# The bias of the last token stage as a product of a row of ones with the bias row

## The diff under test

In the last token stage GpSimd's addition of the bias (`bias_f`) and VectorE's wait for it are gone. Instead each group's ffn starts its bank with one more product: a row of 128 ones (`pair_ones`, one partition, float32) by the bias row (256 columns, float32, one partition). The six ffn products then add to the same bank. The middle stage keeps GpSimd's addition.

```diff
     else:
-        lag = dict(project=0, stat_f=0, rstd_f=0, norm_f=1, bias_f=2, turn_f=2, ffn=3)
+        lag = dict(project=0, stat_f=0, rstd_f=0, norm_f=1, turn_f=2, ffn=3)
...
                         dve.wait_ge(y_done, n + 1)
-                        if stage == "ffn":
+                        if stage == "ffn" and middle:
                             dve.wait_ge(bias_added, g + 1)
                         dve.tensor_tensor(X(g), y_bank[n % 2][:], X(g), ALU.add).then_inc(y_added, 1)
...
                             else:
+                                if last_phase:
+                                    pe.matmul(bank, w["pair_ones"][0:1, :], w["bias"][0:1, 1, :], start=True,
+                                              stop=False)
                                 for p, (c, x_half, w_half) in enumerate(PRODUCTS):
                                     last = pe.matmul(bank, xT["f"][:, g % 2, x_half, c, x * P:(x + 1) * P],
-                                                     w["ffn"][:, w_half, c, :], start=(p == 0),
+                                                     w["ffn"][:, w_half, c, :], start=(p == 0 and middle),
                                                      stop=(p == len(PRODUCTS) - 1))
```

## The computation

```python
x = x + attn_a(layernorm(x), w_qkv, w_proj, b_proj)   # 16 heads, window of 32 to each side
x = x + ffn(layernorm(x), CB, SCB, bias)
x = x + attn_b(layernorm(x), Wq, Wk, Wv, Wo)          # 16 heads, causal
x = x + ffn(layernorm(x), CB, SCB, bias)

def ffn(x, CB, SCB, bias):
    out = jnp.einsum('bsk,nk->bsn', x, CB)
    return out * (SCB * (1.0 / 127.0)) + bias
```

## Where the time went without the edit

| what | value |
|---|---|
| time, median of 3 runs | 523.9 us (522.96 to 524.03) |
| the profiled execution's own time | 523.79 us |
| its span, slowest core (core 4) | 522.0 us (cores 510.7 to 522.0) |
| TensorE busy | 428.7 us (82%) |
| VectorE busy | 344.0 us (66%) |
| ScalarE busy | 281.6 us (54%) |
| GpSimd busy | 137.0 us (26%) |
| first product of the last stage starts | 494.7 us |
| last addition of the last stage starts | 518.9 us |

### One profiled run, no edit

The page is one execution under the profiler, slowest core; times in us unless marked ns, Lnnn a source line. Parts: engine busy times, 40 slices in busy tenths (PEclk is TensorE's granted clock), DMA queues, the critical chain, the costliest instruction groups (busy, mean ns, idle before and its releaser), DMA issues. The chain is left out here.

```text
span 522.0 us, 14724 instructions; the slowest of 8 cores (510.7 to 522.0 us)
## 1 busy us (share of the span) xinstructions
PE 428.7 (82%) x5802; PEld 259.5 (50%) x5802; DVE 344.0 (66%) x809; ACT 281.6 (54%) x411; POOL 137.0 (26%) x299
## 2 busy tenths in 40 slices
PE   1659958959698755899997999999999999995766
PEld 0659923536455544799981333333334433432345
DVE  3625534626344025999748889999999999873065
ACT  3436531436444704655540345787777788886523
POOL 1312216222123134755200220223521010001065
PEclk9997965588879967999996559999999999999789
DMA  7788995752516323112655202314001000000011
GB/s 212 157 168 180 270 245 122 109 121 43 130 32 141 66 75 69 42 53 68 172 141 161 65 17 72 91 41 117 4 6 31 20 18 1 25 3 23 14 39 65
DMA packets 54301, 44.76 MB, mean 86 GB/s; under 512 B 13656, under 2 KB 48952, under 8 KB 54232
## 3 DMA queue, kind: packets, MB, share of 16 engines
q1 hardware_dynamic: 54232, 43.82, 35.5%
HBM read 26.95 MB, written 13.11 MB: 77 GB/s over the span
## 5 line engine op out<-in xcount | busy, mean ns | idle before, releaser
L1437 ACT ACTIVATE causal_probs<-causal_s_bank 128x1024 f32<-128x1024 f32 (+3 forms) x160 | 138.8, 895 | 42.2 <-PE causal_s_bank L1222 22.4
L1492 DVE TENSOR_REDUCE causal_part<-causal_m_bank 128x1 f32<-128x512 f32 x192 | 118.8, 683 | 9.3 <-PE causal_m_bank L1343 7.7
L1343 PE MATMUL causal_m_bank<-key_rows,query_rows 48*128 48x512 f16 (+1 forms) x320 | 105.6, 395 | 10.0 <-DVE causal_part L1492 4.5
L1222 PE MATMUL causal_s_bank<-query_rows,key_rows 52*128 52x256 f16 (+3 forms) x640 | 98.7, 267 | 1.0 <-DMA query_rows<-causal_top_rows 0.2
L1292 PE MATMUL causal_o_bank<-causal_probs,causal_V 128*17 128x256 f32 (+3 forms) x1280 | 93.5, 366 | 0.7 <-ACT o_sb L1413 0.6
L1482 DVE TENSOR_REDUCE window_part<-window_m_bank 128x4 f32<-128x512 f32 x64 | 41.2, 686 | 51.4 <-PE window_m_bank L1334 51.3
L1488 DVE CUSTOM_DVE_ANT_0 causal_junk<-causal_m_bank,masks 128x256 bf16<-128x256 f32 (+1 forms) x128 | 63.8, 552 | 6.9 <-PE causal_m_bank L1343 6.3
L1222 PEld LDWEIGHTS causal_s_bank<-query_rows,key_rows 52*128 52x128 f16 x640 | 36.8, 97 | 56.2 <-issue 28.2
L1343 PEld LDWEIGHTS causal_m_bank<-key_rows,query_rows 48*128 48x128 f16 x320 | 27.6, 95 | 42.2 <-DVE causal_part L1492 23.3
L1437 ACT ACTIVATE window_probs<-window_s_bank 128x1024 f32<-128x1024 f32 x32 | 31.7, 1013 | 13.0 <-PE window_s_bank L1259 13.0
L302 POOL TENSOR_TENSOR at<-at,inv 64x512 f32<-64x512 f32 (+1 forms) x10 | 16.9, 1695 | 81.6 <-DMA inv<-attn_inv 81.6
(11 more groups left out here) (160 smaller groups left out, 720.2 us busy)
## 6 DMA issues: line engine op xcount, KB each, us to landing
window_V<-values SPq DMA_DIRECT2D x8, 544.0 KB, 6.8
query_rows<-sided_q_parts SPq DMA_DIRECT2D x12, 192.0 KB, 5.1
key_rows<-sided_k_parts SPq DMA_DIRECT2D x12, 192.0 KB, 5.9
values<-first_v_rows SPq DMA_DIRECT2D x8, 272.0 KB, 7.3
values<-middle_v_rows SPq DMA_DIRECT2D x8, 272.0 KB, 2.8
causal_V<-values SPq DMA_DIRECT2D x8, 272.0 KB, 4.0
X<-in_x SPq DMA_DIRECT2D x8, 256.0 KB, 8.5
sided_q_parts<-first_parts SPq DMA_DIRECT2D x8, 256.0 KB, 7.1
```

The lines of the kernel that those rows point to most:

```text
L1222: last = pe.matmul(bank[:, off:GW], KA[rows, at, PAD + kb * P:PAD + (kb + 1) * P], QA[rows, at, PAD + g * GW + off:PAD + (g + 1) * GW], st ...
L1343: last = pe.matmul(bank_of("job", i + a)[:, h * n:(h + 1) * n], QA[rows, at + h, PAD + t * P:PAD + (t + 1) * P], KA[rows, at + h, PAD + c ...
L1437: act.activation(probs[:, u % PROBS, HE * half:HE * (half + 1), off:GW], s_bank[:, n_half % 2, :, off:GW], ACT.Exp, scale=exp_scale).then_ ...
L1492: ins = dve.tensor_reduce(part[:, j, t, c:c + 1], bank[:, 0:n], AX, ALU.max)
```

## Forecast, written ahead of the run

In the last 25 us TensorE's gapless loop, with GpSimd just behind, was taken to set the pace. 1.29 - 0.38 + 0.43 = +1.34 us gave 525.2 us, range 523.9 to 526.5.

## Timing with the edit

New time over old: 1.0165, so slower.

| kernel | median us | ratio to before, 95% interval |
|---|---|---|
| changed kernel, first timing (6 runs; before 523.43 in 6) | 531.58 (528.22 to 535.81) | 1.0165 [1.0131, 1.0199] |
| changed kernel, timed again beside the experiments (10 runs; before 525.82 in 31) | 530.07 (523.47 to 535.0) | 1.0034 [0.998, 1.0088] |

The medians are of all runs; the ratios, and the means over cores further down, are of undisturbed runs alone. The medians rose by 8.15 and 4.25 us. The first ratio is clear of 1, the interval of the second includes 1. The kernel before itself took 523.43 us in one set of runs and 525.82 us in the other, so the size is uncertain.

What follows compares the result with a forecast made beforehand.

Steps and rivals of the forecast that it cites:

- TensorE's loop has no gap, so a product in it moves the next projection: Last 25 us: TensorE goes from projection to projection in 1.97 us without a gap, so each added product delays the next.
- The new product takes about 0.43 us, as two records of a projection: Each ffn on TensorE: two 256-column records, priced from four projection records taking 0.86 us, so about 0.43 us.
- The counter-case: Products slip into TensorE's waits and waits behind GpSimd's bias go: 0.4 to 0.7 us gained, about 523.3 us; no own chance.
- Three products come before the last projection, 1.29 us: Ffn of groups 1, 2 and 3, after the last attention span's scaling, delay last projection and statistics by 3 x 0.43 us.
- After it the chain is serial, and only the last ffn's product counts, 0.43 us; the ffn of groups 4 to 6 have idle time around them: After the last statistics: turn, split, ffn, addition; the last ffn's product adds 0.43 us, those of groups 4 to 6 nothing.
- Without GpSimd's bias the last statistics are taken up 0.38 us earlier: Last group: statistics ready at 514.12 wait for GpSimd's bias addition until 514.50; removing it gives back at most 0.38 us.

## Looking back

### Why the prediction was wrong

The given time was 525.2 us with a range of 523.9 to 526.5 us; 531.58 us was measured first and 530.07 us the second time (before: 523.43 and 525.82 us). The medians moved the way that was forecast. The size was missed, because the new product was priced at 0.43 us and cost 0.82 us.

**The main cause.** The bias product has one row, and in these traces TensorE does not load weights under a running product of another height: the first load of the one-row product, and then that of the ffn behind it, starts only with the first record of its own product. The load side idles 0.17 us before the one-row product and 0.33 us before the ffn; with a product over 128 rows it shows no such idle time. By the ends of the groups the one-row product takes 0.62 us and the ffn after it 0.91 us, where the same product over 128 rows takes 0.43 us and leaves the ffn at 0.71 us. So each product costs 0.43 us as such and 0.39 us for its height.

Take the stretch from the end of the last scaling to the end of the last addition, on cores whose clock did not fall. It went from 13.52 us before to 16.27 us with the one-row product, and to 14.39 us with the product over 128 rows. So of 2.75 us, 1.88 us are the one-row form, and 0.87 us are what a product of full height costs with GpSimd's additions gone. With the one-row product in and GpSimd's additions kept, the stretch was 16.25 us again; with both left out it was 12.98 us. So the product makes the loss, not the taking away of GpSimd's work. With the product over 128 rows the kernel took 525.15 us, against 525.82 us before and 530.07 us for the change.

The Trainium skill, "TensorEngine Tiling (Array Packing)", section "Key Properties", states that a change of the tiling mode drains TensorE. The idle load side agrees with that if a product of one row counts as such a change, which no row of the traces says. No run separates the wait for a drain from the load itself; the 0.19 and 0.20 us that come on top are each about one load. The Trainium skill, "TensorE: Matmul & The Clock Gate", section "LDWEIGHTS (loading the stationary operand)", has a load of few rows take as long as one of 128. The trace agrees: one-row loads took 183 ns and full ones 189 ns (medians).

**Step by step.**

- "TensorE's loop has no gap, so a product in it moves the next projection": right only in part. The 1.97 us were read from start to start; the work in the loop is 1.79 us by the ends of its groups. The chain that ended last before the change ran mainly over GpSimd and ScalarE: on core 1, from 498 to 508 us, 45% of it was GpSimd's work on the statistics, 24% ScalarE's normalising and 14% TensorE. With the product over 128 rows the three products before the last projection moved it by 0.96 us (6.84 us from the end of the scaling, against 5.88 us before), not by 3 x 0.43 = 1.29 us.
- "The new product takes about 0.43 us, as two records of a projection": this is the step that failed. The figure was taken from products of 128 rows and holds for one of them (0.43 us measured). The one-row product costs 0.62 us, with 0.20 us more in the ffn behind it, and the loop went from 1.97 to 2.62 us. The counter-case, that a product of one row needs little, was wrong the other way round.
- "Three products come before the last projection, 1.29 us": the count was right, the sum was not. From the end of the scaling to the start of the last projection, the changed kernel needs 504.92 - 496.92 = 8.00 us on core 0 and the kernel before 504.33 - 498.45 = 5.88 us on core 1, both without a fall of the clock: 2.12 us more.
- "After it the chain is serial, and only the last ffn's product counts, 0.43 us; the ffn of groups 4 to 6 have idle time around them": wrong with the dearer product. The idle time filled up, and TensorE alone makes the chain to the last ffn, with all products from group 1 to group 7 in it. From the start of the last projection to the end it took 8.27 us in place of 7.64 us, so +0.63 us where the prediction had 0.43 - 0.38 = +0.05 us. With the product over 128 rows these were 7.55 us, 0.09 us less than before, so at full height this step comes out nearly right.
- "Without GpSimd's bias the last statistics are taken up 0.38 us earlier": about right by itself. With the addition taken out and no product put in, the stretch fell by 0.54 us to 12.98 us, though the time of 523.45 us is not clear of that before. In the changed kernel this gain vanished, since GpSimd then waited 1.28 us for the statistics.
- The clock was not in the sum. In the profiles of the changed kernel it fell to its lower level in the last stretch on five of eight cores, and on five of the six that can be compared in the second; before on three of eight, with no bias at all on one of eight, with the product over 128 rows on none. Where it fell in the changed kernel the stretch was 17.84 us and more, against 16.26 to 16.30 us on the other cores. On the slowest cores of the two first profiles it fell before the change as well as after it, and there the stretch grew by 3.10 us, 0.35 us more than on the undisturbed cores. That the one-row product makes the clock fall more often is suggested by the counts and not shown.

Two errors worked against each other: the idle time in the loop made the products cheaper than forecast, and their height made them dearer. That the product over 128 rows took 525.15 us, close to the 525.2 us given, is luck: the kernel before took 525.82 us in that set of runs, and the stretch grew by 0.87 us where the sum had 1.34 us.

**What stays open.** The longer stretch accounts for 2.75 us on an undisturbed core and 3.10 us between the slowest cores of the two first profiles. The mean span over the eight cores rose by about as much, from 518.7 us to 521.3 and 520.7 us in the two timings. The medians of the slowest core's time rose by 8.15 and by 4.25 us. In the first timing the slowest core lay 8.6 us above the mean of the eight, against 5.3 us in the kernel before and 5.7 us in the second timing, and the kernel before itself was 2.39 us faster in that set than in the other. Why the first six runs had so slow a core every time is not settled.

### What to carry to other kernels

Before an operation is moved to an engine that looks free, read the idle time in that engine's loop in the very stage, by the work in it and not from start to start: TensorE had 1.79 us of work in a loop of 1.97 us, so anything over 0.2 us was bound to show, while the GpSimd additions it replaced cost 0.54 us in all. Price a product of another height by a product of that height, with the weight loads on both sides of it, not by its columns. If a bias must go into the bank, a tile of 1/128 by the bias in all partitions cost 0.39 us less per product here than a row of ones by one row; even so the stretch stayed 0.87 us longer than with GpSimd's additions.

### What the runs showed of the hardware

Between two products of full height a weight load ran under the product before it: with the bias product over 128 rows the first load for a projection started at 503.35 us, while the records of the ffn before it ran to 502.57 + 1.06 = 503.63 us. At the change to a one-row product and back it did not, at 0.39 us for each such product.

On the two cores followed here TensorE's clock fell in a long wait or soon after one, and then stayed low while TensorE was busy without a gap. In a kernel with the one-row product beside GpSimd's addition, TensorE of core 3 was busy for 6.10 of the 10 us before 504 us, and the clock fell in a wait of 2.04 us for the scaling. It then stayed at the lower level (0.50, 1.2 GHz) for 12 us; windows of that core, with TensorE's busy time first and the granted clock as PEclk:

```profile
core 3: us, PE busy (x) PEld busy (x) DVE busy (x) ACT busy (x) POOL busy (x), PEclk, DMA share, GB/s
494.00:504.00 10.00, 6.10 (x28) 4.25 (x28) 6.03 (x17) 2.37 (x5) 6.06 (x18) 0.95 0.12 29
...
503.00:503.50 0.50, 0.00 (x0) 0.00 (x0) 0.42 (x1) 0.00 (x0) 0.50 (x1) 0.58 0.00 0
...
504.00:508.00 4.00, 3.85 (x9) 2.40 (x10) 1.98 (x6) 0.87 (x2) 0.47 (x3) 0.50 0.10 33
508.00:512.00 4.00, 4.00 (x13) 3.14 (x14) 1.27 (x3) 0.45 (x2) 1.38 (x3) 0.50 0.11 36
512.00:516.00 4.00, 4.00 (x14) 2.92 (x12) 1.06 (x5) 0.42 (x1) 1.84 (x5) 0.50 0.11 35
```

Its stretch took 22.11 us, against 16.25 us on core 0 of the same execution. In the kernel before, on core 4, the clock fell 1.1 us after a wait of 2.86 us for the scaling, and the lower level lasted little more than 2.7 us, with TensorE busy without a gap there too:

```profile
504.60:505.80 1.20, 1.13 (x7) 0.98 (x7) 0.44 (x2) 0.00 (x0) 0.00 (x0) 1.00 0.07 14
505.80:508.50 2.70, 2.70 (x13) 2.43 (x11) 1.88 (x5) 0.87 (x2) 1.31 (x5) 0.50 0.15 49
508.50:511.50 3.00, 3.00 (x19) 2.50 (x18) 2.21 (x6) 1.11 (x3) 1.55 (x5) 0.88 0.14 46
```

Why the one lasted longer than the other is not shown. With the product over 128 rows, which has the same columns, the clock fell in the stretch on none of eight cores; it is a count over one execution, not a proof.
